# Ending a block of engine programs without GpSimd's drain

**Profile.** How to read it: one execution, slowest core, us unless ns; L and a number is a source line. 1 busy time by engine, 2 the same in 40 slices (tenths; PEclk the granted TensorE clock), 3 DMA queues, 4 the chain that set the end, 5 groups by cost and what they waited for, 6 DMA issues and landing times.

```text
span 47.6 us, 1022 instructions
## 1 busy us (share of the span) xinstructions
PE 38.4 (81%) x277; PEld 31.9 (67%) x277; DVE 36.0 (76%) x183; ACT 20.9 (44%) x58; POOL 26.1 (55%) x43
## 2 busy tenths in 40 slices
PE   1999769899999498999999999999999984435000
PEld 1998559899975285989985997998889740101000
DVE  2329996557999998999999868379897999975000
ACT  0073033533110349636789766333454968740000
POOL 4997400377798487830643620366060869798700
PEclk9999999999999999999999999999999999985555
DMA  0379950003458899960000002103300030302330
GB/s 0 77 160 372 401 198 7 0 7 110 121 157 256 343 363 389 384 201 3 0 0 0 0 0 71 53 0 117 110 0 7 0 110 0 110 28 83 110 110 0
DMA packets 2837, 5.31 MB, mean 111 GB/s; under 512 B 592, under 2 KB 848, under 8 KB 2832
## 3 DMA queue, kind: packets, MB, share of 16 engines
q1 hardware_dynamic: 1584, 2.50, 14.7%
q0 software_dynamic: 672, 1.84, 12.5%
q10 hardware_dynamic: 576, 0.92, 5.4%
HBM read 2.36 MB, written 1.05 MB: 72 GB/s over the span
## 4 chain that ended last, share of the span: by engine, by line
PE 53%; DMA 12%; DVE 8%; issue 6%; POOL 6%; ACT 5%; ACTq 3%; POOLq 3%
PE ps_h L958 25%; PE ps_y L968 18%; DMA w_nat<-in_L_ffn_weight 12%; POOL out L282 4%; PE ps_xt L926 4%; DVE xs L474 3%; PE ps_o L999 3%; POOLq L66 3%; ACTq L321 2%; ACT w_abs L357 2%; POOL r L277 1%; ACT z L335 1%; ACT z_square L342 1%; DVE res L522 1%; PE ps_qt L987 1%
## 5 line engine op out<-in xcount | busy, mean ns | idle before, releaser
L282 POOL DMA_INDIRECT out<-res,token_of x7 | 7.1, 1018 | 5.8 <-DVE res L522 5.6
L265 POOL DMA_INDIRECT xs<-in_x,token_of x7 | 7.0, 1000 | 5.1 <-DVE token_of L634 3.5
L331 ACT ACTIVATE silu<-ps_h 128x256 f32<-128x256 f32 x14 | 5.3, 382 | 7.1 <-PE ps_h L958 6.9
L958 PE MATMUL ps_h<-xn_t,tile_w 128*128 128x128 f32 x56 | 7.7, 280 | 0.7 <-issue 0.7
L958 PE MATMUL ps_h<-xn_t,ctx_t 128*128 128x128 f32 (+1 forms) x56 | 7.6, 283 | 0.3 <-ACT xn_t L327 0.2
L958 PEld LDWEIGHTS ps_h<-xn_t,ctx_t 128*128 128x128 f32 x56 | 6.9, 191 | 1.1 <-issue 1.0
L958 PEld LDWEIGHTS ps_h<-xn_t,tile_w 128*128 128x128 f32 x56 | 6.8, 192 | 1.1 <-issue 1.1
L968 PE MATMUL ps_y<-tile_w,gu 128*128 128x256 f32 x28 | 7.3, 383 | 0.0
L277 POOL TENSOR_TENSOR r<-square_sum,minus_half 128x1 f32<-128x1 f32 x8 | 4.8, 600 | 4.0 <-ACT z_square L342 3.8
L462 DVE TENSOR_TENSOR gu<-ps_h,silu 128x256 f32<-128x256 f32 x14 | 5.9, 420 | 1.4 <-ACT silu L331 1.3
L968 PE MATMUL ps_y<-ctx_t,gu 128*128 128x256 f32 x28 | 6.8, 383 | 0.0
(11 more groups left out here) (115 smaller groups left out, 59.4 us busy)
## 6 DMA issues: line engine op xcount, KB each, us to landing
tile_w<-ctx_t SPq DMA_DIRECT2D x7, 256.0 KB, 3.8
ctx_t<-in_ctx ACTq DMA_DIRECT2D x2, 256.0 KB, 5.3
ctx_t<-in_ctx SPq DMA_DIRECT2D x2, 256.0 KB, 5.0
w_nat<-in_L_ffn_weight ACTq DMA_DIRECT2D x1, 256.0 KB, 5.7
xs<-in_x ACTq DMA_DIRECT2D x1, 128.0 KB, 2.6
out<-res SPq DMA_DIRECT2D x1, 128.0 KB, 1.9
xs<-in_x,token_of POOLq DMA_INDIRECT x7, 3.4
out<-res,token_of POOLq DMA_INDIRECT x7, 2.5
```

Source lines behind the costliest of these rows:

```text
L265: G.indirect_dma_start(out=xs[:, t, :], out_offset=None, in_=x_rows, in_offset=bass.IndirectOffsetOnAxis(ap=token_of[:, t - 1:t], axis=0), ...
L282: G.indirect_dma_start(out=out_rows, out_offset=bass.IndirectOffsetOnAxis(ap=token_of[:, t - 1:t], axis=0), in_=res[:, t, :], in_offset=No ...
L331: A.activation(silu[:, i, :], ps_h[i % 2][:, 0:F], ACT.Silu).then_inc(silu_ready, 1)
L958: last = M(ps_h[i % 2][:, f * P:(f + 1) * P], w[:, k * F + f * P:k * F + (f + 1) * P], rows[:, k * P:(k + 1) * P], start=(k == 0), stop=(k ...
```

**Starting point.**

| | us |
|---|---|
| time, median of 3 runs | 49.3 (49.27 to 49.76) |
| the profiled execution: its own time | 49.34 |
| the profiled execution: span, first to last instruction | 47.6 |
| TensorE (PE) busy | 38.4 (81% of the span) |
| VectorE (DVE) busy | 36.0 (76%) |
| GpSimd (POOL) busy | 26.1 (55%) |
| ScalarE (ACT) busy | 20.9 (44%) |

**Task.**

```python
def experts(h, token_ids, ctx):                 # 4 experts of 256 x 256
    expert = minimum(clip(token_ids, 0, 12499) // 3125, 3)
    out = zeros_like(h)
    for e in range(4):
        g = silu(einsum('bsd,fd->bsf', h, ctx[e]))
        u = einsum('bsd,fd->bsf', h, ctx[e])
        y = einsum('bsf,df->bsd', g * u, ctx[e])
        out = where((expert == e)[..., None], y, out)
    return out

def ffn(x, weight):
    alpha = maximum(mean(abs(weight)), 1e-8)
    w_q = clip(round(weight / alpha), -1, 1)
    beta = maximum(max(abs(x), axis=-1, keepdims=True) / 127, 1e-8)
    x_q = clip(round(x / beta), -127, 127)
    return einsum('bsi,oi->bso', x_q, w_q) * alpha * beta

x = x + experts(layernorm(x), itok, ctx)        # x: 4 x 256 x 256
x = x + ffn(layernorm(x), weight)
```

**Patch.** The block that holds the five programs is opened with `no_gpsimd_drain=True`. Then the block's end has no drain instruction on GpSimd; the programs themselves are the same, and SP's two waits for the stores stay.

```diff
-        block = stack.enter_context(nc.Block())
+        block = stack.enter_context(nc.Block(no_gpsimd_drain=True))
```

**After the run.** New time over old: 0.987, so faster.

The changed kernel takes 48.8 us (median of 6 runs, 48.49 to 48.99) against 49.34 us (median of 6, 49.27 to 50.08) for the kernel before: a ratio of 0.987, 95% interval 0.9823 to 0.9917. It is faster by about 1.3% (0.41 to 0.87 us by the interval), 0.54 us by the medians; some 0.35 us was forecast. The profiled execution took 48.81 us, with a span of 47.1 us (before: 49.34 and 47.6).

A forecast was written before the change was run, and what follows sets the result against it. The last scatter bounds the end, which waits for GpSimd's drain last, SP almost as late. Removing some 0.35 us exposed, nothing added, takes the span from 47.6 to about 47.25 and the time from 49.3 to 48.95 us, range 48.7 to 49.3.

The forecast's parts named there:

- only the exposed end of the 3.3 us drain would be won: Block's end: of GpSimd's 3.304 us drain, only SP's arrival (about 47.0) to drain's end (about 47.4) is won, some 0.35 us.
- the time would fall by 0.35 us and stay within 1%: Whole kernel: span 47.6 to about 47.25 us, time 49.3 to 48.95, 0.7% faster; within 1% given 0.74.
- this one term: Block's end: GpSimd's drain removed, some 0.35 us exposed behind SP's arrival; nothing added, the last 0.15 us of steps stay.
- the gain passes 1% only if that end comes earlier too: Block's end: the sum stays short of 1%, which would need 0.49 us, unless SP's own end comes earlier.
- The chance of more than 1%: Whole kernel: chance given to a result faster by over 1%, 0.22.
- the wait would not move behind the span: Outside the span, in the timed 1.7 us: if the drain's wait moves there, 0.35 us come back, time 49.4; slower by over 1%: 0.04.
- the drain's 3.3 us are a wait: GpSimd's drain at the block's end: nearly all its 3.304 us lies beside the last store's landing, a wait inside the drain.

**Why the prediction had the cause right and the size too small.**

**The main cause.** The kernel got faster because the end of the block no longer waits for GpSimd's drain. That drain ended at about 47.4 us, 0.35 to 0.4 us after SP, the next to arrive, was done at 47.0. With the drain put back alone, as the last instruction of GpSimd's program and the rest of the change kept, the kernel took 49.27 us, 1.0003 of the kernel before. With a wait for the same stores in the drain's place it took 48.91 us. So it is the drain, neither the waiting for the stores nor the other form that the block's end takes without it.

**That only the exposed end of the 3.3 us drain would be won: right.** SP still waits for every store (until 46.8 us before and 46.6 us after the change), and nearly 3 us of the drain, from its start at 44.1 us to SP's arrival at 47.0, lay beside SP's wait. From the start of the last scatter to the end of the span it is 3.2 to 3.3 us in the three profiles in which the drain starts ahead of the last scatter, and 2.9 to 3.0 us in the three without a drain: 0.32 us less on average (3.24 and 2.92, each span less its scatter's start). SP's wait at the block's end fell from 0.6 to 0.2 us.

**That the time would fall by 0.35 us and stay within 1%: too small, and this is the step that failed.** The sum had this one term. It left SP's own end, at about 47.0 us, where it was, and held that the gain passes 1% only if that end comes earlier too. It did: SP's drain was at 46.8 us, because the last scatter started at 44.14 and not 44.34 us. The term itself was sized well (0.32 us by the traces). The whole difference measured 0.54 us at first (ratio 0.987, interval 0.9823 to 0.9917, that is 0.41 to 0.87 us) and 0.46 us, just under 1%, when it was timed again with more runs (0.9903, interval 0.9868 to 0.9938, that is 0.30 to 0.65 us). The second interval holds the 0.32 us; the first doesn't.

The 0.20 us by which the last scatter came earlier were there by the first sorted tile's transposes (15.46 and not 15.67 us), while the edit is at the block's end. The place of the last scatter doesn't follow the drain either: it was 44.01 us in a kernel with a drain (a wait put ahead of it) and 44.33 us in one without (a wait in its place), and that last kernel, at 48.91 us, was only 0.25 us faster than the kernel before. The unchanged kernel's executions alone ranged from 48.87 to 49.69 us. So the best reading is 0.3 us from the drain and 0.1 to 0.2 us from where the runs of each side happened to fall, which would make it luck on which side of 1% the result came out; that the change also brings a small mean gain ahead of the last scatter is neither shown nor shut out, and what sets that place from run to run stays open. The chance of more than 1% was put too low for a sum of 0.7% measured against such a spread.

**That the wait would not move behind the span, the prediction's way to a slower kernel: right.** The timed execution is 1.71 us longer than the span after the change (48.81 and 47.1) and 1.74 us before.

**That the drain's 3.3 us are a wait: only in part, which didn't touch the sum.** The prediction speaks of a wait inside the drain. With GpSimd made to wait until every row had landed, the drain still took 1.203 us and the kernel 49.78 us, slower by 0.6 us. Started early, as in the kernel before, the drain ended 0.6 us after SP's wait for the stores (46.8 and 47.4), and SP itself took 0.2 us more to be done (47.0), so that about 0.35 us was left on the path. If it has the same 1.2 us of work there, it does about half of that beside the landing; no run shows this split. Reading a drain's duration as "the landing, and a little" fails in a kernel where it starts late.

The Trainium skill says in "Perfetto Trace Analysis", section "DMA Instruction — SWDGE (GPSIMD)", that the recorded end of a DMA issued from GpSimd is when its descriptors are made and not when the data has moved. The traces agree that the record ends ahead of the landing: the last scatter's is 0.96 us long, and the scatters land a median 2.5 us after their issue, which is why GpSimd's last scatter looks done at 45.3 us in the kernel before and the kernel isn't.

**What to carry to other kernels.**

Where one engine already waits for every store, ask of a closing drain when it ends beside that wait, not how long it lasts: of 3.3 us only about 0.35 us were on the path. Check the place of the last store in several profiles before crediting the whole difference to the change, since here it moved by 0.3 us from profile to profile without following the drain. If an engine has to know that its own DMAs have landed, a semaphore wait added nothing to the end here, and a drain behind it made the kernel 0.6 us slower than before; the block's end without either rests here on SP's waits for the stores, and leaving those out was not tried.

**What the runs showed of the hardware.**

A GpSimd drain behind fourteen indirect DMAs that had all landed took 1.203 us, the same to the nanosecond in two kernels, and a second drain right behind it 34 ns. At the start of the kernel, before GpSimd had issued any DMA, a drain took 173 ns (kernel before and changed kernel). In the three profiles in which the drain began ahead of the last scatter it lasted 3.30 to 3.52 us, and each time it ended 0.6 us after SP's wait for the same stores. Whether the 1.2 us grow with the number of DMAs issued, or are the price of the first drain after any DMA or behind a wait, stays open.
